# A tower of four transformer blocks on one core: expert products with weights held still, and layer norms issued further ahead

**Trace summary.** The page is one execution under the profiler, slowest core; times in us unless marked ns, Lnnn a source line. Parts: engine busy times, 40 slices in busy tenths (PEclk is TensorE's granted clock), DMA queues, the critical chain, the costliest instruction groups (busy, mean ns, idle before and its releaser), DMA issues.

```text
span 742.2 us, 15543 instructions
## 1 busy us (share of the span) xinstructions
PE 602.5 (81%) x5863; PEld 401.1 (54%) x5863; DVE 481.4 (65%) x1553; ACT 340.6 (46%) x621; POOL 313.6 (42%) x462
## 2 busy tenths in 40 slices
PE   2699695999999879999999999677771345899997
PEld 0254463666666648777777778565550234433332
DVE  3135375655555847787877888798958775466654
ACT  1011062565555565555554554344423576544452
POOL 8000112222222445776767576766632786230000
PEclk9969787999999989999999999867755555799999
DMA  9664200000000000000000000000000000000101
GB/s 174 131 142 100 72 2 1 2 2 3 1 3 2 2 1 1 3 1 1 1 1 1 2 1 1 2 2 1 3 2 0 0 1 1 1 22 21 24 21 29
DMA packets 34961, 14.53 MB, mean 20 GB/s; under 512 B 31996, under 2 KB 33336, under 8 KB 34888
## 3 DMA queue, kind: packets, MB, share of 16 engines
q1 hardware_dynamic: 34024, 12.84, 8.4%
q0 software_dynamic: 864, 0.71, 0.5%
HBM read 9.35 MB, written 4.19 MB: 18 GB/s over the span
## 4 chain that ended last, share of the span: by engine, by line
PE 46%; DVE 19%; issue 16%; POOL 13%; ACT 3%; DMA 2%; SPq 1%; POOLq 0%; DVEq 0%; ACTq 0%
PE bank L1428 41%; POOL rstd L538 6%; DVE xn L1102 5%; DVE st L1086 3%; DVE late L1214 2%; DVE mv L1090 2%; DMA stage<-in_x_dram 2%; POOL xcat L584 1%; PE bank L1542 1%; DVE lg L1181 1%; POOL rstd L566 1%; ACT arena L748 1%; PE bank L1855 1%; SPq L497 1%; DVE lg L1195 1%
## 5 line engine op out<-in xcount | busy, mean ns | idle before, releaser
L1428 PEld LDWEIGHTS bank<-w,arena 128*128 128x128 f32 x1024 | 124.4, 194 | 6.8 <-issue 0.3
L1428 PE MATMUL bank<-w,arena 128*128 128x64 f32 x1024 | 123.6, 275 | 0.0
L793 ACT ACTIVATE arena<-bank,b1c,wscale 128x512 f32<-128x512 f32 x128 | 92.3, 775 | 44.5 <-PE bank L1428 44.3
L1428 PE MATMUL bank<-x,whi 128*128 128x512 f16 (+1 forms) x256 | 86.6, 385 | 4.7 <-ACT arena L793 4.7
L538 POOL TENSOR_TENSOR rstd<-rstd,minus_half 128x4 f32<-128x4 f32 x80 | 84.6, 1057 | 6.3
L1428 PE MATMUL bank<-x,wlo 128*128 128x512 f16 (+1 forms) x256 | 86.4, 383 | 0.0
L1110 DVE COPY arena<-bank 128x512 f32<-128x512 f32 x80 | 53.6, 689 | 47.5 <-PE bank L1428 45.5
L1102 DVE TENSOR_SCALAR xn<-h,mv,rstd 128x64 f32<-128x64 f32 (+1 forms) x192 | 68.4, 418 | 22.7 <-POOL rstd L538 18.4
L1542 PE MATMUL bank<-ident,xcat 128*128 128x128 f16 x256 | 30.3, 254 | 63.6 <-POOL xcat L584 63.6
L703 ACT ACTIVATE x<-bank 128x512 f16<-128x512 f16 (+1 forms) x64 | 38.2, 597 | 93.6 <-PE bank L1428 49.3
L1214 DVE TENSOR_TENSOR late<-bank,lg 128x512 f32<-128x512 f32 x64 | 44.0, 687 | 34.0 <-PE bank L1428 34.0
(11 more groups left out here) (230 smaller groups left out, 1188.9 us busy)
## 6 DMA issues: line engine op xcount, KB each, us to landing
stage<-in_x_dram SPq DMA_DIRECT2D x8, 576.0 KB, 6.8
tokens<-late SPq DMA_DIRECT2D x8, 256.0 KB, 2.2
h<-tokens SPq DMA_DIRECT2D x8, 256.0 KB, 3.1
out_dram<-h SPq DMA_DIRECT2D x16, 128.0 KB, 2.0
arena<-in_L_ffn_W_dram SPq DMA_DIRECT2D x2, 256.0 KB
w<-in_L_ffn_W_dram POOLq DMA_DIRECT2D x1, 256.0 KB, 6.8
wo_a<-in_L_attn_Wo_dram SPq DMA_DIRECT2D x2, 128.0 KB, 8.3
arena<-in_L_ffn_W_dram SPq DMA_DIRECT2D x2, 128.0 KB
```

The lines of the kernel that those rows point to most:

```text
L793: nc.scalar.activation(gbuf[:, ck.u, e, :], bank_of(ck, "up", f"e{e}")[:, :], ACT.Gelu, bias=b1c[:, e:e + 1], scale=scale_of(wscale, "W1") ...
L1428: return mm(out, lhsT, rhs, start=start, stop=stop)
```

**Starting point.**

| | before |
|---|---|
| median of the runs | 742.8 us |
| the profiled execution, its own time | 744.03 us |
| span of the profile | 742.2 us |
| mean granted TensorE clock | 0.873 |
| PE busy | 602.5 us (81%), 5863 instructions |
| PE weight loads busy | 401.1 us (54%) |
| DVE busy | 481.4 us (65%), 1553 instructions |
| ACT busy | 340.6 us (46%), 621 instructions |
| POOL busy | 313.6 us (42%), 462 instructions |
| instructions in all | 15543 |
| gelu on ACT, 128 instructions of 128 x 512 | 92.3 us busy, 775 ns each |
| b2 product on PE, 32 records | 11.1 us busy |
| inverse root on POOL, 80 instructions | 84.6 us busy, 1057 ns each |

**Task.**

```python
def reference(x, ...):                     # x: 128 images of 96 x 96
    # tokens: 2-level Haar transform, 7 maps, each resized to 8 x 8; 64 tokens of width 64
    maps = wavedec2_maps(x[:, 0], 2)
    proc = [jax.image.resize(m, (B, 8, 8), method='bilinear') for m in maps]
    feat = jnp.stack(proc, axis=1).reshape(B, 7, 64).transpose(0, 2, 1)
    h = feat @ W + b

    # 1. sigmoid attention, 8 heads
    q, k, v = ln(h) @ Wq, ln(h) @ Wk, ln(h) @ Wv      # each reshaped to (b, s, f, head)
    attn = jax.nn.sigmoid(jnp.einsum('bifh,bjfh->bijh', q, k) * SCALE)
    h = h + jax.nn.relu(jnp.einsum('bijh,bjfh->bifh', attn, v).reshape(b * s, f * 8) @ Wo)

    # 2. 8 experts, top 2, the layer norm taken twice
    xn = ln(ln(h)) * gamma + beta
    top_vals, top_idx = jax.lax.top_k(jnp.einsum('bsd,de->bse', xn, Wr) + br, 2)
    w_full = jnp.einsum('bsk,bske->bse', softmax(top_vals), one_hot(top_idx, 8))
    y = 0
    for e in range(8):
        g = jax.nn.gelu(jnp.einsum('bsd,dh->bsh', xn, W1[e]) + b1[e], approximate=False)
        y = y + (jnp.einsum('bsh,hd->bsd', g, W2[e]) + b2[e]) * w_full[..., e, None]
    h = h + y

    # 3. softmax attention, one head, then a batch norm
    x = ln(h)
    score = softmax(jnp.einsum('bnd,bmd->bnm', x @ Wq + bq, x @ Wk + bk) / d_a)
    t = jnp.einsum('bnm,bmd->bnd', score, x @ Wv + bv) @ Wl + bl
    h = h + jax.nn.relu(batch_norm(t)) + x

    # 4. 8 dense experts of two batch-normed layers, mixed by a softmax gate over the mean token
    h = h + dense_experts(ln(h))
    return h
```

**Modification.**

- Images are loaded with two neighbouring rows in one descriptor (768 B in place of 384 B), so that an image lies on 48 partitions, and eight images of a group on each half of the partitions. The row resize then takes, for each half, two accumulating passes of 48 rows (even and odd), with a semaphore between the halves.
- Norms, their scaling and their transposes are placed by tables (`norms_at`, `scales_at`, `turns_at`) over one count of steps `t` through all blocks: the first eight chunks' norms run during the token stage, those of the expert block during the attention, and those of the softmax block during the experts. Buffers of the norms are four deep, and x in f16 and f32 is kept for all chunks. ScalarE does the scaling for the first two blocks, by scale and shift.
- Attention issues the Q product of the next chunk between the scores and the product with V.
- In the expert block W2 of an expert (128 x 64) is held and the hidden activations of a chunk stream past it, 512 columns; two experts fill the two halves of one bank. Routing is done for four chunks at a time, its weights are transposed, stored to DRAM and loaded back spread over 64 partitions for each expert (128 KB each, eight a chunk). VectorE adds b2 and multiplies in one instruction; GpSimd adds the four pairs in three instructions; TensorE folds the two halves and turns the result back in four matmuls against a constant; VectorE adds it to h. The b2 product is gone.

The diff, cut to its core:

```diff
 PREP_AT = (1, 2, 3, 4, 5, 6)
-LN_STEPS = (2, 7, 2, 2)
-RT_TANH = 13
-RT_STEPS = 18
+LN_STEPS = (4, 9, 2, 2)
+RT_TANH = 12
+RT_STEPS = 17
+BATCH = 4
+TOKEN_TURNS = 8
+
+
+def norm_of(n):
+
+    return n // CHUNKS, n % CHUNKS
+
+
+def norms_at(t):
+
+    if t < 0:
+        return [2 * t + 12, 2 * t + 13] if t >= -6 else []
+    if t < 2:
+        return [12 + 2 * t, 13 + 2 * t]
+    if t < CHUNKS:
+        return [CHUNKS + t - 2]
+    if t == CHUNKS:
+        return [2 * CHUNKS - 2, 2 * CHUNKS - 1]
+    return [CHUNKS - 1 + t] if t <= 2 * CHUNKS else []
+
+
+def scales_at(t):
+
+    return norms_at(t - 1)
+
+
+def turns_at(t):
+
+    return norms_at(t - 2)
...
+MOE_NORM_OF = [m + 2 for m in range(CHUNKS - 2)] + [CHUNKS, CHUNKS]
+ROUTE_FROM = 9
...
@@ -178,14 +227,17 @@
 
 
 def plan_ring(ring):
+    ring.plan("att", 0, ATT_Q)
     for c in range(CHUNKS):
-        ring.plan("att", c, ATT_Q + ATT_V + ATT_S)
+        ring.plan("att", c, ATT_V + ATT_S)
+        if c + 1 < CHUNKS:
+            ring.plan("att", c + 1, ATT_Q)
     ring.plan("up", 0, [(f"e{e}", "A") for e in range(E)])
     for c in range(CHUNKS):
-        for t in range(CT):
+        for k in range(PAIRS):
             if c + 1 < CHUNKS:
-                ring.plan("up", c + 1, [(f"e{e}", "A") for e in (2 * t, 2 * t + 1)])
-            ring.plan("down", c, [(f"t{t}", "V")])
+                ring.plan("up", c + 1, [(f"e{e}", "A") for e in (2 * k, 2 * k + 1)])
+            ring.plan("down", c, [(f"k{k}", "V")])
     ring.plan("soft", 0, [("q", "V"), ("k", "A"), ("v", "V"), ("s", "V")])
     for c in range(CHUNKS):
...
             def load_images(g):
-                sp.dma_start(img[:, g % 4], x[g * GROUP:(g + 1) * GROUP, 0].rearrange("b r c -> r b c")
-                             ).then_inc(s_img[g % 4], 16)
+                n = GROUP // 2
+                for half in (0, 1):
+                    sp.dma_start(img[64 * half:64 * half + R // 2, g % 4],
+                                 x[g * GROUP + n * half:g * GROUP + n * half + n, 0].rearrange("b (r s) c -> r b s c", s=2)
+                                 ).then_inc(s_img[g % 4], 16)
...
+            def store_weights(b):
+
+                sp.wait_ge(wt_ready, b + 1)
+                sp.dma_start(wT_dram[BATCH * b:BATCH * b + BATCH].rearrange("c e (t n) -> (c e t) n", t=CT), wtT[:, :]
+                             ).then_inc(wt_stored, 16)
+                sp.wait_ge(wt_stored, 16 * (b + 1))
+
+            def spread_weights(c):
+
+                for k in range(PAIRS):
+                    if c >= 2:
+                        ring.wait_emptied(sp, Chunk(c - 2, c % 2, c - 2, False), "down", f"k{k}")
+                    for e2 in (0, 1):
+                        sp.dma_start(bw[64 * e2:64 * e2 + 64, c % 2, k, :], wT_dram[c, 2 * k + e2].partition_broadcast(D)
+                                     ).then_inc(bw_loaded[c % 2][k], 16)
+
+            sp.wait_ge(rows_done, GROUPS)
+            store_weights(0)
+            for c in range(CHUNKS):
+                spread_weights(c)
+                if c in (1, 5, 9):
+                    store_weights(c // 4 + 1)
+
...
+                if stage <= 1:
+                    ln_wait()
+                    ln(nc.gpsimd.tensor_tensor(rstd[:, 6, :], mv[:, u, :, 0], rstd[:, u, :], ALU.mult))
+                    ln_wait()
+                    ln(nc.gpsimd.tensor_tensor(shift[:, u, :], zero4[:, :], rstd[:, 6, :], ALU.subtract))
                 assert k[0] == LN_STEPS[stage]
 
-            def low_part(ck, n, stage):
+            def low_part(n):
                 pool.wait_ge(n_hi, n + 1)
-                nc.gpsimd.tensor_tensor(xcat[:, :, D:2 * D], xn[:, :, ck.u if stage else 0, :], xcat[:, :, 0:D],
+                nc.gpsimd.tensor_tensor(xcat[:, n % 4, :, D:2 * D], xn[:, :, n % 4, 0, :], xcat[:, n % 4, :, 0:D],
                                         ALU.subtract).then_inc(n_split, 1)
 
+            def norms(t):
+                for n in norms_at(t):
+                    roots_of(n)
+                for n in scales_at(t):
+                    low_part(n)
+
+            for g in range(GROUPS):
+                if g == PREP_AT[1]:
+                    pool.wait_ge(prep_dve, PRODUCTS_MAX)
+                    max_over_partitions(0, 2)
+                if g == PREP_AT[3]:
+                    pool.wait_ge(prep_dve, EPS_ADDED)
+                    inverse_root(s12[:, :, :], s12[:, :, :]).then_inc(prep_pool, 1)
+                norms(g - GROUPS)
 
             def attention_body(ck):
-                roots_of(ck.c + 2, ck.u, 0 if has(ck, 2) else 1)
+                norms(ck.c)
                 pool.wait_ge(av_relu, ck.c + 1)
                 nc.gpsimd.tensor_tensor(tiles_of(h, ck), tiles_of(h, ck), resid[:, ck.u], ALU.add
                                         ).then_inc(att_added, 1)
...
-            def expert_sum(ck):
+            all_chunks(pool, attention_body)
+
+
+            def expert_sum(ck, k):
 
                 y = prod[:, ck.u]
-                ring.wait_emptied(pool, ck, "down", f"t{CT - 1}")
-                nc.gpsimd.tensor_tensor(y[:, :, 0:4, :], y[:, :, 0:4, :], y[:, :, 4:8, :], ALU.add
-                                        ).then_inc(tree_step, 1)
-                pool.wait_ge(tree_step, ck.c * 3 + 1)
-                nc.gpsimd.tensor_tensor(y[:, :, 0:2, :], y[:, :, 0:2, :], y[:, :, 2:4, :], ALU.add
-                                        ).then_inc(tree_step, 1)
-                pool.wait_ge(tree_step, ck.c * 3 + 2)
-                nc.gpsimd.tensor_tensor(y[:, :, 0, :], y[:, :, 0, :], y[:, :, 1, :], ALU.add
-                                        ).then_inc(tree_step, 1)
-                pool.wait_ge(tree_step, ck.c * 3 + 3)
-                pool.wait_ge(b2_added, ck.c + 1)
-                nc.gpsimd.tensor_tensor(tiles_of(h, ck), tiles_of(h, ck), y[:, :, 0, :], ALU.add
-                                        ).then_inc(moe_added, 1)
+                ring.wait_emptied(pool, ck, "down", f"k{k}")
+                if k > 1:
+                    pool.wait_ge(tree_step, ck.c * 3 + k - 1)
+                nc.gpsimd.tensor_tensor(y[:, 0, :], y[:, 0, :], y[:, k, :], ALU.add).then_inc(tree_step, 1)
+
+            def add_x(n):
+
+                ck = Chunk(n % CHUNKS, n % 2, n % CHUNKS, False)
+                nc.gpsimd.tensor_tensor(tiles_of(h, ck), tiles_of(h, ck), xn[:, :, n % 4, 0, :], ALU.add
+                                        ).then_inc(hx_added, 1)
 
...
+                expert_sum(ck, 1)
+                expert_sum(ck, 2)
+                for n in norms_at(ck.c + CHUNKS):
+                    roots_of(n)
+                for n in scales_at(ck.c + CHUNKS):
+                    low_part(n)
+                    if n >= 2 * CHUNKS:
+                        add_x(n)
+                expert_sum(ck, 3)
+
...
                 copy(zbuf[:, g % 2].rearrange("c o (b i) -> c o b i", b=GROUP),
                      bank[1][0:R, :].rearrange("c (b o i) -> c o b i", b=GROUP, o=4)).then_inc(z_copied, 1)
+
+            def high_part(n):
+
+                act.wait_ge(n_scaled, n + 1)
+                wait_if(act, x16_turned, n - 3)
+                copy(xcat[:, n % 4, :, 0:D], xn[:, :, n % 4, 0, :]).then_inc(n_hi, 1)
+
+            def scale(n):
+
+                stage, c = norm_of(n)
+                act.wait_ge(ln_step, ln_base(n) + LN_STEPS[stage])
+                if n >= 4:
+                    act.wait_ge(n_split, n - 3)
+                    act.wait_ge(x32_ready, min(n - 3, CHUNKS))
+                for t in range(CT):
+                    dst, src = xn[:, t, n % 4, 0, :], h[:, c * CT + t, :]
+                    if stage == 0:
+                        dst, src = xn[:, t, n % 4, :, :], bc(src.unsqueeze(1), [P, 2, D])
+                    last = nc.scalar.activation(dst, src, ACT.Identity,
+                                                bias=shift[:, n % 4, t:t + 1], scale=rstd[:, n % 4, t:t + 1])
+                last.then_inc(n_scaled, 1)
+
+            def norms(ns):
+                for n in ns:
+                    scale(n)
+                for n in ns:
+                    high_part(n)
...
+                t = ck.c + CHUNKS
+                router_tanh(t - 1)
+                for e in range(E):
                     if has(ck, 1):
...
+                        if e == 0 and has(ck, -1):
+
+                            act.wait_ge(ring_full, ring.filled(ck, "down", f"k{PAIRS - 1}", 1))
+                        gelu(later(ck, 1), e)
+                    if e == 2:
+                        x16_out(turns_at(t)[0], bank[6])
+                    if e == 6:
+                        for n in turns_at(t)[1:]:
+                            x16_out(n, bank[6])
+                    if e == 5:
+                        for n in scales_at(t):
+                            if n < 2 * CHUNKS:
+                                scale(n)
+                            high_part(n)
+
+            for e in range(4, E):
                 gelu(Chunk(0, 0, 0, False), e)
```

(218 more changed lines are left out.)

572 lines of the change are left out of this document (242 added, 330 removed).

**Effect.** Faster: a run takes 5.1% less time than it did.

The changed kernel takes 702.1 us (median; 701.3 to 702.6), the kernel before 745.9 us in the same comparison (736.8 to 750.7). The ratio is 0.949, with a 95% interval of 0.942 to 0.956: faster, by 42.4 us in the two profiled executions. The forecast was 645 us (615 to 685), so the direction holds and the size doesn't: less than half of the 98 us came.

What follows compares the result with a forecast made beforehand. The prediction took TensorE to set the expert block's pace. From 743 us it took off 57 (experts), 12 (attention), 10 (junction) and 19 (softmax), giving 645 us, 8 in 10 between 615 and 685.

Steps and rivals of the forecast that it cites:

- TensorE sets the pace: Expert block: the same 5.12 us piece of TensorE's work returns after 12.37 us, so 16 chunks cost about 198 us.
- The size of the experts' gain: Expert block: TensorE work falls to 8.2 us a chunk, the chunk is taken as 8.8 us, saving 57 us.
- The token stage: Token stage: longer descriptors gain about what the second resize pass and eight chunks of norms cost, net nothing.
- Attention with its junction: Attention: next Q product fills the sigmoid wait, 12 us after routers' cost; early expert activations remove about 10 us more.
- the junction to the experts: Attention's end: expert activations issued in the last attention chunk, norms ready, remove about 10 us after 254 us.
- Softmax: Softmax block: chunks 5.35 us apart, tied by the inverse root, lose their norms, 1.2 us each, 19 us in all.
- The last blocks: Last two blocks of the kernel: they stay as they are, no change in time.
- The rival of the forecast: Experts: late spread weights hold VectorE; at 14 us a chunk, 26 us lost, kernel near 769 us; chance of slower 0.03.

**Why the prediction was right in direction and wrong in size.**

The kernel went from 745.9 to 702.1 us (ratio 0.949, interval 0.942 to 0.956), against a forecast of 645. By blocks of the two traces it gains 23.1 us in attention, 31.4 in the experts and 27.7 in softmax, and loses 39.9 in the token stage. The two main causes of the shortfall are this loss, forecast as nothing, and the experts, which gave 31.4 us of the 57 forecast.

**The main cause of the gain in the experts: two limits of nearly the same length were moved together.** One is TensorE's own work. The other is a loop that goes from TensorE's expert product through VectorE's weighing, routing and norms back to TensorE. The expert block takes:

| | all else as before | all else as changed (routing, sums, norms ahead) |
|---|---|---|
| hidden activations held (old product) | 201.8 us | 198.8 us |
| W2 held, 512 columns streaming | 204.8 us | 170.4 us |

Either half of the change alone moves the block by 3 us, up or down; both give 31.4. With W2 held alone TensorE fell to 82% busy and waited for VectorE's router weights instead (13.0 us in 80, 4.5 before), and the kernel took 747.0 us (742.4 for the kernel before beside it). With the rest of the change and the old product, TensorE was busy without a gap, 11.5 us a chunk, and the kernel took 733.6 us (746.2). The steady chunks of that kernel did gain, 0.9 us each on the 12.4; the block lost most of it again at its start, as in the changed kernel. So TensorE's own work left it about 1 us of slack in the 12.4.

That the loop through VectorE by itself is as long is shown less cleanly. With W2 held alone the loop's stretch on TensorE fell from 6.5 to 5.0 us, and VectorE's grew from 6.0 to 8.0; the granted clock fell from 0.98 to 0.88 in that block, and small VectorE instructions lasted ten times as long beside GpSimd's sums. Part of the missing gain may be due to these two, and no run separates them.

**The step that failed in this block: "TensorE sets the pace."** The forecast saw a 5.12 us piece of TensorE's work return each 12.37 us and took the whole period for TensorE's. It was indeed busy 94% of the time. The chain between two such pieces, in the kernel before:

```profile
347.91 5.12 PE bank L1428 x38
...
353.06 0.69 DVE late L1214
...
354.50 2.35 DVE xn L1102 x4
356.85 0.60 DVE late L1214
...
358.67 0.20 DVE lg L1197
...
358.92 0.28 PE bank L1648
```

Of a period of 12.4 us, 5.8 (353.06 to 358.87) are VectorE's, 6.5 TensorE's. The period was a loop through both engines, and TensorE's other work happened to fill nearly all the rest of it. The gain came because the change shortened VectorE's part as well, not from the product alone. Which piece of the rest did it (the routing four chunks at a time, the scaling moved to ScalarE, the sums or the norms ahead) was not tested one by one.

**The size of the experts' gain, 57 forecast, 31.4 measured.** The steady chunk takes 9.7 us and not 8.8: 16 chunks give 15 us. TensorE is busy 9.0 us in a chunk and not 8.2: the products that make the hidden activations and the transposes were left at 3.3 (8.2 less 3.9 for the expert product and 1.0 for the fold) and measure 4.0; the expert product and the fold measure 5.0. With all else as changed, the new product took 2.5 us off TensorE's busy 11.5, where the forecast took 3.8 off. The remaining 0.7 us of the 9.7 it waits for the low part of a norm. GpSimd makes that part behind the second of its three expert sums and behind an inverse root of the next norm, so the steady chunk of the changed kernel is again a loop through a second engine; that another order on GpSimd would free it was not run. The other 11 us are lost at the start of the block, which takes 170.4 us where 16 steady chunks take 155.5; before, the difference was 3.9. Waits of TensorE of 6.7 us (for `xcat`, while GpSimd makes two double inverse roots) and 2.4 us (for a gelu) stand there; the rest of the 11 was not traced to a wait.

**The token stage: 0 forecast, +39.9 us measured. This is the largest miss.** The step said that longer descriptors gain what the second resize pass and eight chunks of norms cost. Two things were wrong in it, and a part of the loss stays open.
- The descriptors gained next to nothing. TensorE waited 15.0 us for images (16.1 before), and an issue of 288 KB landed after 6.4 us where one of 576 KB took 6.8. Taking the two-row loads and the second pass back moved the first attention product 9.4 us earlier in the profiled execution (the kernel to 697.5 us, 4.6 less by the medians): the resize's rows had doubled from 10.1 to 20.2 us.
- The norms were priced as work and not as a ring. A norm goes from VectorE to GpSimd, ScalarE, GpSimd again and TensorE, and each engine takes its steps in its program's order: TensorE waited 16.0 us for low parts in this stage, 5.6 before. Doing the scaling and low parts ahead of the next norms' steps, with the same work, gave 11.9 us (kernel 690.1 us).
- The single pass and the new order together gave 20.8 us (kernel 684.3 us). The other 19 us stay with the norms of eight chunks in this stage: TensorE was busy 5.8 us more than before the change and idle 13.3 us more. Its waits there are 10.0 us for ScalarE's copies of transposed norms (0.7 before) and 7.4 for a low part (5.6 before); what holds ScalarE and GpSimd in turn stays open.

**Attention with its junction: 22 us forecast, 23.1 measured.** The period fell from 9.7 to 7.9 us, with TensorE the whole chain. The steady periods alone would give 16 x 1.8 = 29 us, where the forecast had 12; but the first five chunks took about 12 us each, so that the 10 us forecast for the junction to the experts can't be seen as a gain. The sum came out right by luck: its two terms weren't.

**Softmax: 19 us forecast, 27.7 measured.** The forecast took 1.2 us off each chunk of 5.36. The chain of before passed through the norm's statistics, root and scaling in every chunk; of after, it has TensorE's lines alone, 2.67 us a chunk. Once the norm left the chunk, the period didn't shrink by a part of it but became that of the next limit. Sixteen such chunks are 42.7 us of the block's 60.2; 15 us more go at its two ends than before. No run isolated this; it is read from the two traces.

**The last blocks: 0 forecast, -0.1 measured.** The rival of the forecast, spread weights that arrive late, was wrong: with these loads made for two chunks only, the kernel took 702.0 us, and 702.1 with all of them.

The errors account for the whole gap: 39.9 in the token stage, plus 25.6 in the experts, less 8.7 in softmax and 1.1 in attention, is 55.7 us, and 645 + 55.7 is 700.7, where the profiled execution spans 699.8.

**What to carry to other kernels.**

When one engine is busy 94% of a loop, follow the chain once around before calling it the bound: if a second engine owns a stretch of it (here 5.8 of 12.4 us), a cut on the first alone may give nothing, and two changes that look separate may pay only together. Then follow it again in the changed kernel. Work moved ahead into an earlier stage isn't free there even where its engines look half idle; lay out the order in which each engine takes the steps, and put nothing that waits for another engine ahead of the stage's own product. Price a split of a matmul into two passes by its records (here double), and don't set a load's assumed gain against it until a row shows that the load is what is waited for longer.

**What the runs showed of the hardware.**

- After a `PARTITION_ALL_REDUCE`, GpSimd stands idle for about 7 us before its next ordinary instruction, with no releaser in the profile: 7.0 us in the kernel after, 6.6 to 7.7 in the other kernels. GpSimd's timeline of the kernel after:

```profile
61.66 0.38 POOL L630 PARTITION_ALL_REDUCE wmax<-wmax  x1 [47.14 <-DVE wmax L1070]
69.05 0.19 POOL L649 TENSOR_TENSOR rstd<-mv,ln_eps 128x4 f32<-128x4 f32 x1 [7.01 <-issue]
```

  In the kernel before, the gap behind the first such instruction lay inside a wait of 13.3 us and cost nothing. With norms in the token stage it stands in their way. The second such reduction, early in the attention, has a gap on either side in both kernels (6.0 and 6.8 us before, 5.8 and 6.9 after), and TensorE's longest wait of the attention, 8.7 us in both, ends behind the low part that follows it; no run moved it. The Trainium skill, GPSIMD Engine Reference, section 2.1 Instruction dispatch, says that the first call to a freshly loaded kernel pays about 6 us with no visible instruction. The gap here has about that size, and lies behind the reduction, ahead of an ordinary instruction.
- A small VectorE instruction can last ten times as long while a GpSimd instruction runs. The same compare on 128x32 elements takes 0.18 us at its shortest, and in the timeline of the kernel before with only W2 held:

```profile
375.01 2.36 POOL L612 TENSOR_TENSOR late<-late 128x1024 f32<-128x1024 f32 x1
...
375.48 1.94 DVE L1181 TENSOR_TENSOR lg<-iota,top 128x32 f32<-128x32 f32 x1
```

  It ends at 377.42, GpSimd's at 377.37. The Trainium skill, SBUF — State Buffer, section "SBUF: two separate sides", has VectorE instructions with two SBUF inputs and GpSimd ones that read SBUF share a port pair that is held for a whole instruction; by that rule, the trace agrees. This is a part of what VectorE's stretch of the loop costs.
- Two rows in a descriptor (768 B) in place of one (384 B) gave no earlier first images here: the first resize starts at 10.8 to 11.5 us with two rows, and at 9.5 to 11.1 with one. TensorE's wait for images is 14.3 to 15.0 us in all with two, 16.1 to 17.6 with one, beside a resize that takes twice as long in the first case.
